# One queue for the large loads behind products of ones, the MLP's layer norm in the turned copy, and a new order

### What is the reference?

```python
def mlstm(x):                                    # per head, D = 64, 8 heads
    q, k, v = x @ Wq.T, x @ Wk.T / 8, x @ Wv.T
    i, f, o = exp(x @ Wi.T + bi), exp(x @ Wf.T + bf), sigmoid(x @ Wo.T + bo)
    C = f * C + i * outer(v, k); n = f * n + i * k          # a scan over the tokens
    h = C @ q / max(|n . q|, 1) * o
    return layernorm(h, ln_g, ln_b) @ W_out.T
def layer(x):                                        # twice, weights of its own each
    h = shift_token(x)                           # half of the channels from the token before
    q, k, v = split(h @ wqkv)
    q, k = rotary_xpos(l2norm(q) * qs, l2norm(k) * ksc)
    x = x + local_attention(q, k, v) @ wo        # window 64, looks one window back
    h = layernorm(shift_token(x)) * lg + lb
    a, g = split(h @ w1 + b1)
    return x + (a * gelu(g)) @ w2 + b2
```

### Which lines change?

- All large loads go through SyncE's queue, in the order of use, with one transfer and one semaphore for each of the mLSTM's four weights. The bias rows move to ScalarE's queue.
- TensorE runs 46 products of ones into the first bank before anything else, as soon as the tile of ones is set.
- The MLP's layer norm scale and bias are applied where ScalarE copies the turned tile out of PSUM (affine_T). The first MLP weights are loaded straight to their place; their scaling and the folding of the bias go.
- The raw output weights and rotary tables lie in the buffers prod and sqr and not in those of the last sequence.
- The picks are built at 128 x 8 and then copied to 128 x 8 x 128.
- SLOTS and BANKS are new throughout; the diff shows the first rows of each. In SLOTS the five places are TensorE, ScalarE, VectorE, GpSimd and SyncE, and the four numbers in each are the sequences.

```diff
-        "picks": (None, None, None, (  0,), None),
-        "masks": (None, None, None, (  2,), None),
-        "scale_weights": (None, (  4,), None, (  3,), None),
-        "scale_tables": (None, None, None, (  6,), None),
-        "split_biases": (None, None, (  2,), None, None),
-        "fold_biases": ((  8,), None, ( 11,), None, None),
+        "picks": (None, None, None, (  1,), None),
+        "masks": (None, None, None, (  5,), None),
+        "scale_weights": (None, None, None, (  4,), None),
+        "scale_tables": (None, None, None, (  7,), None),
+        "split_biases": (None, None, (  7,), None, None),
+        "fold_biases": (( 18,), None, ( 16,), None, None),
...
-        "x_stats": (None, None, (  0,   6,   7,   4), (  1,   5,   7,   4), None),
-        "x_norm": (None, None, (  1,   9,  12,   8), None, None),
-        "x_turn": ((  0,  11,  35,  12), (  0,   8,  19,   7), None, None, None),
-        "gates": ((  1,  15,  37,  14), (  3,  10,  22,  14), (  3,  15,  29,  18), None, None),
-        "heads_q": ((  2,  17,  60,  38), (  1,  11,  30,  21), None, None, None),
-        "gate_bias": ((  4,  18,  46,  22), None, (  5,  17,  34,  19), None, None),
-        "heads_k": ((  5,  23,  61,  34), None, ( 10,  20,  49,  28), None, None),
...
+        "x_stats": (None, None, (  0,   2,  14,   5), (  0,   2,   9,   3), None),
+        "x_norm": (None, None, (  1,   4,  15,   8), None, None),
+        "x_turn": ((  0,   5,  43,  29), (  0,   2,  19,  14), None, None, None),
+        "gates": ((  1,   8,  44,  36), (  1,   8,  27,  18), (  3,   9,  39,  30), None, None),
+        "heads_q": ((  6,  10,  45,  31), (  4,   7,  25,  15), None, None, None),
+        "gate_bias": ((  3,  12,  62,  40), None, (  6,  13,  47,  33), None, None),
+        "heads_k": ((  2,  11,  58,  39), None, ( 10,  11,  48,  35), None, None),
...
 BANKS = (
-    "0123456702314567205631473620536210435672516702541367025431627501642375062314606230142753160245316023",
...
+    "0123456701475601475620317452065250746250371462537015203175426031577603421532415376012453172603164503",
...
 )
...
+        head_of = sb("head_of", [P, H], BF16)
         ones_bf = sb("ones_bf", [P, P], BF16)
...
-        b1_c = sb("b1_c", [P, 2 * DEPTH, 3])
+
+        def b1_of(l, half, k):
+            at = B1 + (2 * (l - 1) + half) * 3 + k
+            return cols[0:HB[k][1], at:at + 1]
+
...
-        lent = work[SEQS - 1]
-        w1_raw = lent[:, 0:DEPTH * 2 * HID].rearrange("p (l n) -> p l n", l=DEPTH)
-        at = DEPTH * 2 * HID
-        w_out_raw = lent[:, at:at + 4 * C].rearrange("p (k c) -> p k c", k=4)
-        at += 4 * C
-        tables = lent[:, at:at + NT * 4 * D].rearrange("p (t n) -> p t n", t=NT)
-        raw_end = at + NT * 4 * D + DEPTH * 2 * D
-        tables_at = at
-        at += NT * 4 * D
-        scales = lent[:, at:at + DEPTH * 2 * D].rearrange("p (l w d) -> p l w d", l=DEPTH, w=2)
-        lnb_w = kT[SEQS - 1]
+
         NB = HD + DEPTH * C
-        flat_th = th[SEQS - 1][:, :, :].rearrange("p t n -> p (t n)")
-        bias_n = flat_th[0:1, 0:NB]
-        bias_rest = qT[SEQS - 1][:, :, :].rearrange("p a t -> p (a t)")[0:1, 0:NB]
+        flat_prod, flat_sqr = ([t[:, :, :, :].rearrange("p u h d -> p (u h d)") for t in pair] for pair in (prod, sqr))
+        w_out_raw = flat_prod[0][:, 0:4 * C].rearrange("p (k c) -> p k c", k=4)
+        lnb_w = flat_prod[0][:, 4 * C:4 * C + 4 * P].rearrange("p (k c) -> p k c", k=4)
+        raw_rotary = flat_prod[1][:, 0:NT * 4 * D + DEPTH * 2 * D]
+        tables = raw_rotary[:, 0:NT * 4 * D].rearrange("p (t n) -> p t n", t=NT)
+        scales = raw_rotary[:, NT * 4 * D:].rearrange("p (l w d) -> p l w d", l=DEPTH, w=2)
+        bias_n, bias_rest = (t[0:1, 0:NB] for t in flat_sqr)
 
         banks = [Bank(psum(f"bank{j}"), sem(f"bank{j}_evacuated")) for j in range(8)]
 
 
         gates_loaded = sem("small_weights_loaded")
...
+        q_loaded, k_loaded, v_loaded, o_loaded = (sem(f"mlstm_{n}_weights_loaded") for n in "qkvo")
         raw_loaded = sem("raw_weights_loaded")
         layer_loaded = sem("layer_weights_loaded")
         bias_loaded = sem("bias_rows_loaded")
+        ones_ready = sem("ones_ready")
         ident_ready = sem("identity_ready")
         picks_ready = sem("picks_ready")
         masks_ready = sem("masks_ready")
         zeros_ready = sem("zeros_and_ones_ready")
         lnb_ready = sem("spread_layer_norm_bias_ready")
         w_out_ready = sem("scaled_output_weights_ready")
-        w1_ready = sem("scaled_mlp_weights_ready")
         rot_tables_ready = sem("scaled_rotary_tables_ready")
-        folded_ready = sem("folded_biases_ready")
         bias3_ready = sem("split_biases_ready")
 
...
                     wait_evacuated(made[b, l, "nT"])
-                    once.wait(qk_loaded, 16)
+                    once.wait(q_loaded if name == "q" else k_loaded, 16)
...
                     wait_evacuated(made[b, l, "nT"])
-                    once.wait(vo_loaded, 16)
+                    once.wait(o_loaded if gate else v_loaded, 16)
...
                     if l == MLSTM:
                         once.wait(w_out_ready, 1)
                     else:
-                        once.wait(layer_loaded, 16 * 3)
+                        once.wait(layer_loaded, 16 * 4)
...
                     wait_evacuated(made[b, l, "sT"])
-                    once.wait(layer_loaded, 16 * 3)
+                    once.wait(layer_loaded, 16 * 4)
...
                     wait_evacuated(made[b, l, "nT"])
-                    once.wait(w1_ready, 1)
+                    once.wait(layer_loaded, 16 * 4)
                     use = claim((b, l, f"up{k}"))
                     T.matmul(use.tile[0:m, 0:SEQ], w1_sb[:, l - 1, HID + a:HID + a + m], nT[b][:, :], start=True, stop=True)
...
                 def fold_biases(b, l):
 
-                    once.wait(raw_loaded, 16 * 3)
+                    once.wait(raw_loaded, 16 * 2)
                     once.wait(lnb_ready, 1)
                     once.wait(gates_loaded, 16)
                     o = claim("out_bias")
                     for k in range(4):
-                        last = T.matmul(o.tile[:, 0:C], lnb_w[:, k, 0:P], w_out_raw[:, k, :], start=(k == 0), stop=(k == 3))
+                        last = T.matmul(o.tile[:, 0:C], lnb_w[:, k, :], w_out_raw[:, k, :], start=(k == 0), stop=(k == 3))
                     full(o, to_dve, last)
-                    o = claim("b1")
-                    for l1 in range(DEPTH):
-                        for w in range(2):
-                            for k, (a, m) in enumerate(HB):
-                                c = (l1 * 2 + w) * 3 + k
-                                last = T.matmul(o.tile[0:m, c:c + 1], w1_raw[:, l1, w * HID + a:w * HID + a + m],
-                                                cols[:, LB + l1:LB + l1 + 1], start=True, stop=True)
-                    full(o, to_dve, last)
+
+
+                pe.wait_ge(ones_ready, 1)
+                for _ in range(46):
+                    T.matmul(banks[int(BANKS[0][0])].tile[:, 0:P], ones_bf[:, :], ones_bf[:, :], start=True, stop=True)
 
                 walk(TENSOR, {
                     "x_turn": lambda b, l: turn_tile(b, l, nrm[b], nrm_ready[b], nrm_ready[b].next(), "nT"),
                     sp.dma_start(x_in[b][:, :, :], xv[b]).then_inc(x_loaded[b].sem, 16)
 
                 load_x(0)
-                sp.dma_start(mw[:, 0:2, :], mlstm_w[:, 0:2, :]).then_inc(qk_loaded, 16)
+                sp.dma_start(mw[:, 0, :], mlstm_w[:, 0, :]).then_inc(q_loaded, 16)
+                sp.dma_start(mw[:, 1, :], mlstm_w[:, 1, :]).then_inc(k_loaded, 16)
                 load_x(1)
-                sp.dma_start(bias_n, bias_rows).then_inc(bias_loaded, 16)
+                sp.dma_start(mw[:, 2, :], mlstm_w[:, 2, :]).then_inc(v_loaded, 16)
+                sp.dma_start(mw[:, 3, :], mlstm_w[:, 3, :]).then_inc(o_loaded, 16)
                 load_x(2)
                 load_x(3)
                 sp.dma_start(w_out_raw, w_out_in).then_inc(raw_loaded, 16)
-                sp.dma_start(w1_raw, w1).then_inc(raw_loaded, 16)
-                sp.dma_start(lent[:, tables_at:raw_end], rotary).then_inc(raw_loaded, 16)
+                sp.dma_start(raw_rotary, rotary).then_inc(raw_loaded, 16)
                 sp.dma_start(wqkv_sb[:, :, :], wqkv).then_inc(layer_loaded, 16)
                 sp.dma_start(wo_sb[:, :, :, :], wo).then_inc(layer_loaded, 16)
+                sp.dma_start(w1_sb[:, :, :], w1).then_inc(layer_loaded, 16)
                 sp.dma_start(w2_sb[:, :, :, :], w2).then_inc(layer_loaded, 16)
 
                 def shift_rows(b, l):
...
                 def picks(b, l):
-                    link(g.memset(pick[:, :, :], 0.0))
+                    link(g.memset(head_of[:, :], 0.0))
                     for part in range(3):
-                        ins = g.affine_select(out=pick[:, :, :], in_=pick[:, :, :], compare_op=ALU.not_equal, fill=1.0,
```

(130 more changed lines are left out.)

### What does the profiler show before the change?

The page is one execution under the profiler, slowest core; times in us unless marked ns, Lnnn a source line. Parts: engine busy times, 40 slices in busy tenths (PEclk is TensorE's granted clock), DMA queues, the critical chain, the costliest instruction groups (busy, mean ns, idle before and its releaser), DMA issues.

```text
span 291.8 us, 6761 instructions; the slowest of 8 cores (288.6 to 291.8 us)
## 1 busy us (share of the span) xinstructions
PE 251.4 (86%) x2476; PEld 186.0 (64%) x2480; DVE 216.3 (74%) x498; ACT 189.0 (65%) x573; POOL 151.8 (52%) x176
## 2 busy tenths in 40 slices
PE   0797999988999949987879999979999898996991
PEld 0475668666856416466766886658657767796791
DVE  2858659889889988999877655988588376644665
ACT  1174595512492456897966989578989997882240
POOL 7448031301154485689765823758876768632212
PEclk9997999999999999999999999999999999998897
DMA  6980000000000002010000110200130000020101
GB/s 105 333 277 37 0 1 2 2 0 3 2 0 18 3 1 65 19 38 0 2 20 1 30 29 0 54 2 0 28 70 0 11 0 11 3 53 3 28 1 54
DMA packets 9859, 9.55 MB, mean 33 GB/s; under 512 B 5729, under 2 KB 7777, under 8 KB 9698
## 3 DMA queue, kind: packets, MB, share of 16 engines
q1 hardware_dynamic: 9538, 8.57, 11.7%
q10 hardware_dynamic: 288, 0.56, 0.5%
HBM read 5.45 MB, written 0.52 MB: 20 GB/s over the span
## 4 chain that ended last, share of the span: by engine, by line
DVE 36%; PE 26%; issue 9%; ACT 9%; DMA 8%; SPq 6%; POOL 5%; DVEq 1%; POOLq 0%; ACTq 0%
DVE prod L1223 8%; PE bank L557 5%; DMA work<-rotary_in 4%; ACT work L992 4%; DVE stats L1071 3%; DMA stream<-stream 3%; SPq L722 3%; PE bank L463 3%; DVE qT L1195 2%; DVE nrm L1084 2%; PE bank L622 2%; DVE nbias L1236 2%; PE bank L623 2%; PE bank L492 2%; PE bank L634 2%
## 5 line engine op out<-in xcount | busy, mean ns | idle before, releaser
L835 POOL TENSOR_TENSOR rotr<-prod 128x512 f32<-128x512 f32 x32 | 41.0, 1280 | 21.6 <-DVEq L1230 13.7
L557 PE MATMUL bank<-wqkv_sb,sT 128*128 128x512 f32 x96 | 46.3, 606 | 4.7 <-DVEq L1229 3.5
L992 ACT ACTIVATE work<-bank,nbias 128x128 f32<-128x128 f32 x128 | 45.2, 393 | 4.9 <-DVE nbias L1236 4.9
L1223 DVE TENSOR_TENSOR prod<-bank,rot 128x1024 f32<-128x1024 f32 x32 | 39.0, 1220 | 6.6 <-ACT sqr L964 3.2
L850 POOL TENSOR_TENSOR work<-work,rden 128x512 f32<-128x512 f32 x32 | 33.0, 1054 | 16.3 <-DVE rden L1249 16.1
L811 POOL TENSOR_SCALAR veps<-mv 128x2 f32<-128x2 f32 x28 | 6.1, 218 | 61.7 <-DVEq L1078 61.4
L842 POOL TENSOR_TENSOR rotr<-rotr,rs 128x1024 f32<-128x1024 f32 x16 | 30.4, 1901 | 4.5 <-ACT rs L975 2.9
L557 PEld LDWEIGHTS bank<-wqkv_sb,sT 128*128 128x128 f32 x96 | 16.5, 190 | 22.6 <-issue 10.9
L992 ACT ACTIVATION_READ_ACCUMULATOR work<-bank,nbias 128x1 f32 x128 | 29.9, 233 | 0.0
L1236 DVE TENSOR_REDUCE nbias<-bank 128x4 f32<-128x512 f32 x32 | 20.6, 678 | 6.5 <-PE bank L588 5.9
L812 POOL TENSOR_TENSOR rstd<-veps,minus_half 128x2 f32<-128x2 f32 x28 | 19.9, 712 | 2.3
(11 more groups left out here) (141 smaller groups left out, 626.7 us busy)
## 6 DMA issues: line engine op xcount, KB each, us to landing
work<-v SPq DMA_DIRECT2D x16, 128.0 KB, 2.3
wqkv_sb<-wqkv_in SPq DMA_DIRECT2D x1, 1536.0 KB, 12.3
stream<-stream SPq DMA_DIRECT2D x16, 56.0 KB, 2.1
work<-w_in SPq DMA_DIRECT2D x1, 682.0 KB, 8.2
x_in<-x SPq DMA_DIRECT2D x4, 128.0 KB, 8.9
mw<-mlstm_w_in ACTq DMA_DIRECT2D x1, 512.0 KB, 8.7
mw<-mlstm_w_in SPq DMA_DIRECT2D x1, 512.0 KB, 8.1
wo_sb<-wo_in SPq DMA_DIRECT2D x1, 512.0 KB, 11.0
```

The source lines that it names most:

```text
L557: T.matmul(use.tile[:, :], sT[b][:, t * P:(t + 1) * P], wqkv_sb[:, l - 1, w * HD:(w + 1) * HD], start=True, stop=True))
L835: link(g.tensor_tensor(added, straight_on, crossed[:, :, ::-1, :], ALU.add))
L992: ins = A.activation(probs[b][t][:, h, :], use.tile[:, j * P:(j + 1) * P], ACT.Exp, bias=nbias[b][:, t, h:h + 1], accum_out=rsum[b][:, t, ...
L1223: V.tensor_tensor(prod[w][:, :, :, :], src, tab, ALU.mult).then_inc(v_step.sem, 1)
```

### How long did it take before?

| | |
|---|---|
| time, median of 3 runs | 294.72 us (294.35 to 295.72) |
| time of the profiled execution | 294.68 us |
| its span, slowest core | 291.8 us |
| spans of the 8 cores | 288.6 to 291.8 us |
| TensorE busy (PE) | 251.4 us, 86% |
| VectorE busy (DVE) | 216.3 us, 74% |
| ScalarE busy (ACT) | 189.0 us, 65% |
| GpSimd busy (POOL) | 151.8 us, 52% |

### Faster or slower?

Change in run time: +2.2%.

The changed kernel takes 300.90 and 301.63 us where the kernel before takes 294.35 to 295.72 us: the ratio is 1.0219, with a 95% interval of 1.0169 to 1.0269. It is about 6.5 us slower; 288.2 us, a gain of 6.5 us, was forecast. It is 290.7 us before and 297.35 us after.

The account below looks back on a forecast made before the run. The prediction took TensorE to bound most of the kernel, with VectorE taking over from 100 to 150 us. Four savings at the start summed to 9.2 us, about 6.5 counted on: 288.2 us, range 282.5 to 294.0.

Parts of the forecast that it names:

- new waits in a new order of stages: Whole kernel after the start: new waits and the thin end take some gain, leaving about 6.5 of 9.2 us.
- The four terms of the start: First 25 us, where TensorE waits and runs slowly: four savings claimed, 9.2 us in sum.
- First term: GpSimd at the start: the first sequence's inverse deviation goes ahead of the picks, saving 2.2 us.
- Second term: TensorE's first projections and value products: quick rate behind the products of ones, 1.8 and perhaps 0.7 us, 2.5 us.
- Third term: TensorE at the start: the 24 products that fold the MLP's bias disappear, saving 2.45 us.
- Fourth term: GpSimd's 7.27 us wait for raw weights: less ahead of the transfer, sparing TensorE about 2 us of running dry.
- TensorE is full behind the start: 60 to 100 us: TensorE busy 38.0 of 40 us, so an earlier start carries through.
- the stretch in which VectorE is full: 100 to 150 us: VectorE busy 46.2 of 50 us, its work unchanged, so an earlier start shifts it too.
- The sentence on the other side: Attention stages: the new order interleaves four sequences less well, losing more than the start gives, near 298 us; slower 0.11.

### Why was the prediction wrong?

**The main cause.** The forecast was a gain of 6.5 us: 9.2 us saved at the start, less 2.7 us for new waits in a new order of stages. The kernel got slower instead, 1.0219 of the time before. The new tables of order and banks cost 2.4% (0.9979 against 1.0219 of the kernel before, 6.4 us of a core's span). With the tables of before and all other edits kept, the kernel took 0.9979 of the time before, with 1 inside the interval (0.9936 to 1.0023), so all the rest of the change together brings 0.6% at most. In busy time times clock, TensorE does 59.0 us of full-speed work between 25 and 100 us with the new tables, 66.9 us with the old ones and all else as changed (69.72 us busy at a clock of 0.96), and 69.7 us before, each on core 0. There the new tables bring 4.9 to 5.9 us of waits for banks that VectorE had not emptied, where there were none; 6.0 us of work are won back between 175 and 275 us.

**The four terms of the start**, 9.2 us together, were for the most part right as single durations and wrong as a sum. This is the first step that failed.
- First term, 2.2 us: GpSimd reaches the first inverse deviation ahead of the picks. It had it ready at 5.50 us and not 7.83. Right.
- Second term, 2.5 us: TensorE at the quick rate behind the products of ones. With the old tables the first eight projections took 1.99 us on all eight cores. In the new order the key products come first, their weights are the second in the queue and land late, and the eight took 1.99 us on three cores and 3.2 to 3.6 us on five; on the core of the profile page TensorE idled for 1.52 us and they took 3.27 us. Without the products of ones the whole kernel takes the same (1.0222 against 1.0219). The Trainium skill (TensorE: Matmul & The Clock Gate, Part 1) says that the throttled state is the default and that activity releases it. The trace agrees: the eight took 3.3 to 3.8 us before, with no products of ones ahead of them, and 1.99 us behind these with the old tables.
- Third term, 2.45 us: the 24 products of the fold. They are gone. Right as work, but they stood ahead of a wait: with the old tables the gap of TensorE behind them, until VectorE has copied the keys, grew from 1.6 to 4.8 us (median of the cores).
- Fourth term, 2 us: GpSimd's wait for the raw weights ends sooner. With the old tables GpSimd goes on behind it 2.7 us earlier (at 14.0 and not 16.7 us, median), though the wait itself is hardly shorter on the cores of the profile pages (6.91 and not 7.27 us), since GpSimd comes to it earlier. The deviations, the copy of the keys and TensorE's first products of weights follow it. This is the term that came through.

The sum was to carry through because TensorE is full behind the start. With the old tables 3.0 us of the 9.2 were there at the first products of weights (21.4 against 24.4 us, medians of eight cores). TensorE's own savings ended in a wait for VectorE, which waited for GpSimd, which waited for the raw weights; I added up savings on an engine that was not the last to be ready. From there the gain did carry, as forecast: 2.2 us at the first rotary product and 2.9 us at the first one of layer 2. Behind that it was lost, 0.8 us being left at the last rotary product and 0.4 at the end, and why is open.

**The price of the new order** was the step that turned the sign. I took off 2.7 us for new waits; measured are 6.4 us, with 0.4 us left at the end of the gain at the start to set against it. The argument that the work of the stretch in which VectorE is full is unchanged and so just shifts was wrong for the new order: VectorE's work is nearly the same (219.7 against 216.3 us), but it comes in another order. The new order starts the first rotary product at 80 us (97 before, medians) and leaves VectorE without one from 118 to 144 us on the core of its profile page; sequence 3 gets to its first one at 142.8 us and not 124.7, and layer 2 begins at 187.6 us and not 178.5. The sentence on the other side named this cause, an order that interleaves the sequences less well, and 298 us, and it was given 0.11; it looked for it in the attention stages, while more than half of the missing work of TensorE is missing ahead of 100 us.

**What does not explain it.** The granted clock is the tempting story: mean 0.95 against 0.985, and low stretches behind the gaps. With products of ones in the gaps the mean rose to 0.98, core 0 held the upper level from 64 us until the work ended, and the kernel took 1.0229 of the time before against 1.0219. So raising the clock that way gained nothing; but the idle products themselves delayed some stages, by 1.8 and 1.1 us in two stretches, and one stretch got 1.9 us shorter, so a share of the clock of some 2 us in the 6.4 is not excluded. Closing the largest gap of TensorE, 5.4 us, by moving two score maxima opened 4.8 us of others and brought nothing (297.65 against 297.35 us). A kernel whose first products of weights came 1.7 to 3.3 us later took no longer (297.45 us). Taking nine table loads, 11.5 us, of late work from ScalarE brought 2.5 us in the new order and 2.2 in the old.

**What stays open.** How much of the 6.4 us is the order of stages and how much the bank list that came with it was not separated, so waits for banks are seen in the trace and not shown to be the cause. The bank list can cost that much and more: another list under the same order took the span from 297.35 to 316.9 us. A kernel with only layer 2 in the old order, meant to tell the mLSTM and layer 1 from layer 2, needed such a list too and told nothing at 342.15 us. That the loss lies ahead of 175 us rests on the traces of the kernels before and after alone.

### What carries over to other kernels?

In a kernel that interleaves several sequences over in-order engines, the order tables and the list of PSUM banks are one design, and a large change to them is an experiment of its own: time it apart from the edits that it comes with. A saving at the start counts only where the engine it frees is what the next stage waits for; follow each microsecond to the next hand-over, on all cores and not on one (here 9.2 were forecast, 3.0 arrived, and 0.4 were left at the end). A low clock behind gaps can be a symptom: fill the gaps with idle products and see whether the span moves, and compare the begin of the same stages too, since the filling has a cost of its own.

### What did the runs show of the hardware?

- The row of the granted clock reads full speed from the first microsecond, before any product has run. But the first eight projections take 472 ns each in the kernel before (from 10.82 us, core 0) and 409 in the changed one (from 9.59 us, core 1), and the same projections take 236 to 249 ns later. On these traces the row is not to be trusted ahead of its first change; the duration of one product is.
- VectorE's normalisation of two tiles took 2.19 us at 149.33 us in the changed kernel, where a pair of the same shape and names takes 0.60 us at 131.91 us. GpSimd's scaling of a rotated tile ran beside it, from 149.43 for 2.00 us. The cause was not tested. The Trainium skill (VectorE: DVE Perf Modes, Two Vector instructions with no wait between them) says that VectorE's second read interface to SBUF is shared with GpSimd, and that an instruction with one tensor input reads through it only in a two-port mode. The coincidence fits that; no run here shows in which mode this one ran, or isolates the effect.

```profile
131.91 0.60 DVE L1077 TENSOR_SCALAR stream<-x_in,mv,rstd 128x128 f32<-128x128 f32 x2
...
149.33 2.19 DVE L1077 TENSOR_SCALAR stream<-x_in,mv,rstd 128x128 f32<-128x128 f32 x2 [0.24 <-DVE prod L1204]
...
149.43 2.00 POOL L837 TENSOR_TENSOR rotr<-rotr,rs 128x1024 f32<-128x1024 f32 x1 [0.18 <-POOL rotr L830]
```

The three rows are from the timeline of the changed kernel, core 1.
